# A graph network's first node pass: x laid out by groups of 32 features, products with U on 32-row quarters of TensorE

**Trace summary.** How to read it: one execution, slowest core, us unless ns; L and a number is a source line. 1 busy time by engine, 2 the same in 40 slices (tenths; PEclk the granted TensorE clock), 3 DMA queues, 4 the chain that set the end, 5 groups by cost and what they waited for, 6 DMA issues and landing times. The chain is left out here.

```text
span 7668.2 us, 165249 instructions
## 1 busy us (share of the span) xinstructions
PE 6424.5 (84%) x39804; PEld 5440.3 (71%) x39804; DVE 5150.4 (67%) x18465; ACT 3627.2 (47%) x10102; POOL 4633.5 (60%) x3930
## 2 busy tenths in 40 slices
PE   8899999999979888888879888888889888888800
PEld 8888888888868766666668766677678666777700
DVE  3399999999968766666668644444468544444478
ACT  3377777777768522222258522222268422222255
POOL 1255656656532488888842488888832578788811
PEclk9999999999989999989889999988989889898855
DMA  7533333333347544444457544444457544444477
GB/s 201 167 70 70 70 71 71 70 71 74 70 134 257 166 73 72 73 71 73 72 147 255 160 74 74 74 75 75 75 180 256 125 74 74 73 75 75 74 246 264
DMA packets 693264, 866.64 MB, mean 113 GB/s; under 512 B 241162, under 2 KB 481774, under 8 KB 693190
## 3 DMA queue, kind: packets, MB, share of 16 engines
q0 software_dynamic: 363776, 514.66, 34.2%
q1 hardware_dynamic: 329126, 350.82, 16.3%
q10 hardware_dynamic: 288, 0.33, 0.0%
HBM read 446.63 MB, written 418.76 MB: 113 GB/s over the span
## 5 line engine op out<-in xcount | busy, mean ns | idle before, releaser
L766 PE MATMUL c_p_z<-s_c_same_b,s_c_mid 128*128 128x256 f32 x3528 | 1307.9, 458 | 339.1 <-DVE s_c_mid L730 336.2
L619 POOL DMA_INDIRECT base<-s_c_out,s_c_slot x784 | 1286.9, 1641 | 275.7 <-issue 236.5
L647 ACT COPY s_c_zt<-c_p_z 128x768 f32<-128x768 f32 x588 | 470.0, 799 | 2018.2 <-PE c_p_z L767 2018.2
L608 POOL DMA_INDIRECT s_c_rows<-table,s_c_from_index x1176 | 1184.0, 1007 | 386.8 <-issue 355.5
L285 POOL DMA_INDIRECT base<-a_out,a_slot x392 | 648.9, 1655 | 636.2 <-PE a_p_xd L467 451.7
L779 PE MATMUL c_p_out<-w_c_out,s_c_zt 128*128 128x160 f32 (+3 forms) x7056 | 1001.5, 295 | 2.3 <-ACT s_c_out L658 1.7
L766 PEld LDWEIGHTS c_p_z<-s_c_same_b,s_c_mid 128*128 128x128 f32 x3528 | 626.2, 222 | 507.6 <-DVE s_c_mid L730 463.1
L779 PEld LDWEIGHTS c_p_out<-w_c_out,s_c_zt 128*128 128x128 f32 x7056 | 964.1, 204 | 2.9 <-ACT s_c_out L658 2.0
L330 ACT ACTIVATE a_prod<-a_tb,a_attr 128x160 f32<-128x160 f32 x3136 | 938.9, 418 | 18.3 <-PE a_tb L452 18.3
L767 PEld LDWEIGHTS c_p_z<-s_c_same_a,s_c_mid 128*128 128x128 f32 x3528 | 793.3, 225 | 144.8
L1160 PE MATMUL n_p_o<-w_node_a,s_n_xta 128*128 128x256 f32 x2352 | 782.4, 414 | 36.8 <-ACT s_n_tout L1022 28.4
(11 more groups left out here) (146 smaller groups left out, 15830.2 us busy)
## 6 DMA issues: line engine op xcount, KB each, us to landing
s_n_src<-base SPq DMA_DIRECT2D x392, 320.0 KB, 3.2
base<-s_n_bout POOLq DMA_DIRECT2D x294, 320.0 KB, 2.5
table<-s_n_tout POOLq DMA_DIRECT2D x294, 320.0 KB, 3.4
s_c_target_row<-dst_row SPq DMA_DIRECT2D x294, 256.0 KB, 3.2
acc<-w_zeros SPq DMA_DIRECT2D x49, 648.0 KB
s_n_agg<-acc SPq DMA_DIRECT2D x98, 324.0 KB, 3.6
f_src<-x SPq DMA_DIRECT2D x98, 322.0 KB, 3.3
base<-f_bout POOLq DMA_DIRECT2D x98, 320.0 KB, 4.0
```

Of the source, the lines that this page charges most:

```text
L608: pool.indirect_dma_start(rows[:, j, t, :], None, table, bass.IndirectOffsetOnAxis(ap=from_index[:, c, 2 * r + t:2 * r + t + 1], axis=0)). ...
L619: pool.indirect_dma_start(acc, bass.IndirectOffsetOnAxis(ap=slot[:, j % 4, t:t + 1], axis=0), out[:, j % 2, t, :], None, compute_op=ALU.ad ...
L647: nc.scalar.copy(zt[:, j % 2, :, :].rearrange("p k e -> p (k e)"), p_z[j % 2][:, 0:6 * P]).then_inc(z_copied, 1)
L766: nc.tensor.matmul(z, mid[:, s, 1, k, :], same_b[:, s, :], start=True, stop=False)
```

**Old kernel.**

| what | value |
|---|---|
| three runs | 7670.7, 7671.01, 7675.52 us |
| median | 7671.01 us |
| profiled execution, own time | 7669.84 us |
| its span | 7668.2 us |
| mean granted TensorE clock | 0.915 of full |
| busy share of the span: PE, PEld, DVE, ACT, POOL | 84%, 71%, 67%, 47%, 60% |
| first_pass, first to last product of the trace | about 31 to 329 us |

**Computes.**

```python
def _L0_gnn_ref(node_features, edge_index, edge_attr_tensor, ..., Wm, bm, Wu, bu):
    ...
    agg = jax.ops.segment_sum(messages, row, num_segments=N_NODES)
    upd = jnp.concatenate([node_features, agg], axis=-1) @ Wu + bu
    return node_features + upd
```

**Change tried.** The host gives x a second time, as `x_segments`: for each partition the four nodes' features stand in five groups, each with 32 features of the four nodes (128 columns). One transpose of a group puts 32 features of node block t on partitions 32t to 32t+31. A quad takes five transposes; the products are 20 matmuls of 32 rows, five accumulated for each of the four blocks, with the four blocks on four quarters of the array's rows. U lies four times over the partitions. Transposed tiles have one PSUM bank each in place of two, products use six banks in turn, one block each, VectorE adds the bias block by block, and the SBUF rings have three buffers.

```diff
-            nc.vector.scalar_tensor_tensor(w["u_a"][:, 0:P], w["ident"][:, :], 2.0, w["u_a"][:, 0:P], ALU.mult,
-                                           ALU.add).then_inc(folded, 1)
...
+            nc.vector.tensor_reduce(w["ident4"][:, :], w["ident"][:, :].rearrange("p (t k) -> p k t", t=4), mybir.AxisListType.X,
+                                    ALU.add).then_inc(ident4, 1)
+            dve.wait_ge(ident4, 1)
+            for s in range(SEGS):
+                part = w["u"][:, s * D + s * NV:s * D + (s + 1) * NV]
+                nc.vector.scalar_tensor_tensor(part, w["ident4"][:, :], 2.0, part, ALU.mult, ALU.add).then_inc(folded, 1)
...
+    ring, banks = 3, 6
...
-        src = sb("src", [P, RING, 4, XW])
-        xta = sb("xta", [P, 2, 4 * P])
-        xtb = sb("xtb", [P, 2, 4 * P])
-        bout = sb("bout", [P, 2, 4, D])
-        p_ta = [pb(f"p_ta{k}") for k in range(2)]
-        p_tb = [pb(f"p_tb{k}") for k in range(2)]
-        p_u = [pb(f"p_u{k}") for k in range(4)]
+        src = sb("src", [P, ring, SEGS, P])
+        xta = sb("xta", [P, ring, 4 * P])
+        xtb = sb("xtb", [P, ring, P])
+        bout = sb("bout", [P, ring, 4, D])
+        p_ta, p_tb = pb("p_ta"), pb("p_tb")
+        p_u = [pb(f"p_u{k}") for k in range(banks)]
...
-                nc.scalar.copy(xtb[:, c % 2, :], p_tb[c % 2][:, :]).then_inc(t_copied, 1)
+                nc.scalar.copy(xtb[:, c, :], p_tb[:, 0:P]).then_inc(t_copied, 1)
...
-                for h in range(2):
-                    dve.wait_ge(u_ready, 2 * q + h + 1)
-                    o = p_u[2 * (c % 2) + h][:, 0:2 * D].rearrange("p (t c) -> p t c", t=2)
-                    nc.vector.tensor_tensor(bout[:, c % 2, 2 * h:2 * h + 2, :], o,
-                                            w["u_bias"][:, :].unsqueeze(1).to_broadcast([P, 2, D]), ALU.add).then_inc(base_done, 1)
+                for t in range(4):
+                    dve.wait_ge(u_ready, 4 * q + t + 1)
+                    nc.vector.tensor_tensor(bout[:, c, t, :], p_u[(4 * c + t) % banks][:, 0:D], w["u_bias"][:, :],
+                                            ALU.add).then_inc(base_done, 1)
...
-                need(pe, t_copied, q - 1)
+                need(pe, t_copied, q)
                 pe.wait_ge(loaded[c], 16 * (i + 1))
-                for t in range(4):
-                    nc.tensor.transpose(p_ta[c % 2][:, t * P:(t + 1) * P], src[:, c, t, 0:P], w["ident"][:, :])
-                    last = nc.tensor.transpose(p_tb[c % 2][:, t * P:(t + 1) * P], src[:, c, t, D - P:D], w["ident"][:, :])
+                for s in range(SEGS):
+                    out = p_ta[:, s * P:(s + 1) * P] if s < 4 else p_tb[:, 0:P]
+                    last = nc.tensor.transpose(out, src[:, c, s, :], w["ident"][:, :])
                 last.then_inc(t_ready, 1)
...
-                for h in range(2):
-                    need(pe, base_done, 2 * (q - 2) + h + 1)
-                    for t in (2 * h, 2 * h + 1):
-                        o = p_u[2 * (c % 2) + h][:, (t % 2) * D:(t % 2 + 1) * D]
-                        nc.tensor.matmul(o, xta[:, c % 2, t * P:(t + 1) * P], w["u_a"][:, :], start=True, stop=False)
-                        last = nc.tensor.matmul(o, xtb[:, c % 2, t * P:(t + 1) * P], w["u_b"][:, :], start=False, stop=True)
-                    last.then_inc(u_ready, 1)
+                for s in range(SEGS):
+                    for t in range(4):
+                        rows = slice(t * NV, (t + 1) * NV)
+                        if s == 0:
+                            need(pe, base_done, 4 * q + t + 1 - banks)
+                        xt = xta[rows, c, s * P:(s + 1) * P] if s < 4 else xtb[rows, c, :]
+                        last = nc.tensor.matmul(p_u[(4 * c + t) % banks][:, 0:D], xt, w["u"][rows, s * D:(s + 1) * D],
+                                                start=(s == 0), stop=(s == SEGS - 1))
+                        if s == SEGS - 1:
+                            last.then_inc(u_ready, 1)
...
-        first_pass(nc, w, dram["x"], bases[0])
+        first_pass(nc, w, dram["x_segments"], bases[0])
...
+    d["x_segments"] = d["x"][:, :D].reshape(QUADS, P, 4, SEGS, NV).transpose(0, 1, 3, 2, 4).reshape(QUADS * P, 4 * D)
...
+    d["u"] = np.tile(u.reshape(SEGS, NV, D).transpose(1, 0, 2).reshape(NV, SEGS * D), (4, 1))
```

More of the change, by code:

```diff
@@ L26 @@
 XW = D + 1
+SEGS = D // NV
 SPARE = PADDED
@@ L73, in prepare @@
         loaded, ready, folded, masks, mm = (sem(n) for n in ("w_loaded", "w_ready", "w_folded", "w_masks", "w_product"))
+        ident4 = sem("w_ident4")
         out_folded, mm2, l0_folded = sem("w_out_folded"), sem("w_product2"), sem("w_l0_folded")
@@ L105, in _ @@
             dve.wait_ge(masks, 1)
-            nc.vector.scalar_tensor_tensor(w["u_a"][:, 0:P], w["ident"][:, :], 2.0, w["u_a"][:, 0:P], ALU.mult,
-                                           ALU.add).then_inc(folded, 1)
-            nc.vector.scalar_tensor_tensor(w["u_b"][P - NV:, P:D], w["ident"][P - NV:, P - NV:], 2.0, w["u_b"][P - NV:, P:D],
-                                           ALU.mult, ALU.add).then_inc(folded, 1)
+            nc.vector.tensor_reduce(w["ident4"][:, :], w["ident"][:, :].rearrange("p (t k) -> p k t", t=4), mybir.AxisListType.X,
[4 more added lines that the diff above has]
+                nc.vector.scalar_tensor_tensor(part, w["ident4"][:, :], 2.0, part, ALU.mult, ALU.add).then_inc(folded, 1)
             dve.wait_ge(mm, 1)
@@ L145, in _ @@
             pool.wait_ge(masks, 1)
-            pool.wait_ge(folded, len(w["factors"]) + 2)
+            pool.wait_ge(folded, len(w["factors"]) + SEGS)
             pool.wait_ge(l0_folded, 1)
@@ L826, in first_pass @@
 def first_pass(nc, w, x, base):
+    ring, banks = 3, 6
+    last_turn = -(-QUADS // ring) - 1
     with ExitStack() as ctx:
@@ L831, in first_pass, with at_quad, quad_turns, turn @@
         pb = lambda name: ctx.enter_context(nc.psum_tensor("f_" + name, [P, 512], F32))
-        src = sb("src", [P, RING, 4, XW])
-        xta = sb("xta", [P, 2, 4 * P])
-        xtb = sb("xtb", [P, 2, 4 * P])
-        bout = sb("bout", [P, 2, 4, D])
-        p_ta = [pb(f"p_ta{k}") for k in range(2)]
-        p_tb = [pb(f"p_tb{k}") for k in range(2)]
-        p_u = [pb(f"p_u{k}") for k in range(4)]
-        loaded = [sem(f"loaded{c}") for c in range(RING)]
-        stored = [sem(f"stored{c}") for c in range(2)]
+        src = sb("src", [P, ring, SEGS, P])
[4 more added lines that the diff above has]
+        p_u = [pb(f"p_u{k}") for k in range(banks)]
+        loaded = [sem(f"loaded{c}") for c in range(ring)]
+        stored = [sem(f"stored{c}") for c in range(ring)]
         t_ready, t_copied, u_ready, base_done = sem("t_ready"), sem("t_copied"), sem("u_ready"), sem("base_done")
         block = ctx.enter_context(nc.Block())
+        def at_quad(i, c):
+            i, c = i + c // ring, c % ring
+            q = ring * i + c
+            if isinstance(q, int) and not 0 <= q < QUADS:
+                return None
+            return i, c, q
+        def quad_turns(eng, step):
+            def turn(i):
+                for c in range(ring):
+                    step(i, c)
+            turn(-1)
+            turn(0)
+            with eng.Fori(1, last_turn - 1) as i:
+                turn(i)
+            turn(last_turn - 1)
+            turn(last_turn)
+            turn(last_turn + 1)
         @block.sync
@@ L848, in step @@
             def step(i, c):
-                at = quad(i, c + 4)
+                at = at_quad(i, c + ring)
                 if at is None:
@@ L852, in step @@
                 i, c, q = at
-                need(sp, t_ready, q - 3)
+                need(sp, t_ready, q - ring + 1)
                 sp.nop(nofuse=True)
[L855 to L858, removed]
+                sp.dma_start(src[:, c].rearrange("p s k -> p (s k)"), x[bass.ds(q * P, P), :]).then_inc(loaded[c], 16)
+            quad_turns(sp, step)
+            for c in range(ring):
+                sp.wait_ge(stored[c], 16 * len(range(c, QUADS, ring)))
         @block.gpsimd
@@ L862, in step @@
             def step(i, c):
-                at = quad(i, c - 1)
+                at = at_quad(i, c - 1)
                 if at is None:
@@ L866, in step @@
                 i, c, q = at
-                pool.wait_ge(base_done, 2 * q + 2)
+                pool.wait_ge(base_done, 4 * q + 4)
                 pool.nop(nofuse=True)
-                pool.dma_start(quad_rows(base, q), flat(bout, c % 2)).then_inc(stored[c % 2], 16)
-            node_turns(pool, step)
+                pool.dma_start(quad_rows(base, q), flat(bout, c)).then_inc(stored[c], 16)
+            quad_turns(pool, step)
         @block.scalar
@@ L874, in step @@
             def step(i, c):
-                at = quad(i, c)
+                at = at_quad(i, c)
                 if at is None:
@@ L878, in step @@
                 i, c, q = at
-                need(act, u_ready, 2 * q - 2)
+                need(act, u_ready, 4 * q - 8)
                 act.wait_ge(t_ready, q + 1)
```

(40 more changed lines are left out.)

**Effect.** Faster: a run takes 0.95% less time than it did.

| what | before | after |
|---|---|---|
| median of four runs | 7673.27 us | 7600.26 us |
| lowest to highest | 7670.7 to 7675.66 us | 7597.91 to 7600.78 us |
| ratio, 95% interval | | 0.9905 (0.989 to 0.992) |
| profiled execution, own time | 7669.84 us | 7600.09 us |
| first_pass, first to last transpose | 27.9 to 324.8 us | 27.7 to 249.7 us |

The kernel is 73.0 us faster by the medians. In the two traces the pass itself is 74.9 us shorter (296.9 against 222.0 us from its first transpose to its last start). Other stages differ by some microseconds either way between two single executions: the first transpose after the edge stage of layer 0 comes 80.4 us earlier (2216.3 and 2135.9 us), the last one of the node passes 71.3 us earlier (5996.9 and 5925.6 us).

The account below looks back on a forecast made before the run. Transfers were to bind the changed pass at 2.28 us a turn, above TensorE's 2.15; taken as 2.3 us, 0.74 less, times 98 turns: minus 73 us, with about 1 us more preparation. Forecast 7599 us, range 7575 to 7648.

Parts of the forecast that it names:

- Quarters overlap as halves do: Products in the changed pass: four quarter passes fit one 160-column pass, ten rounds of 0.136 to 0.15 us, 1.36 to 1.5 us.
- Five transposes for eight, minus 0.33 us: TensorE's transposes in a turn: five in place of eight at 0.109 us each, 0.55 us in all, minus 0.33 us.
- Some 0.2 us stay bare: Before a turn's last block: its first product waits for two VectorE adds of the previous turn, some 0.2 us uncovered.
- Then the transfers bind: DMA in the changed pass: 655 KB a turn at 287 GB/s makes 2.28 us, above TensorE's 2.15 us.
- The two small terms: Preparation loads 0.25 MB more, about 1 us; double buffers that became one hide behind the products.
- TensorE's sum: TensorE's turn: products and transposes 1.9 to 2.05 us, with some 0.2 us bare about 2.15 us.
- The way to the other side: Products: quarters don't overlap, from serial issue or weight loads; turn 6 us, kernel near 7960 us; chance of slower 0.11.

**Why the prediction was right, and where its steps failed.**

**The measured outcome and its cause.** The kernel fell from 7673.27 to 7600.26 us because products on the four quarters of the array run at the same time, so that a round of four quarter passes takes the 0.136 us of one full-array pass. The 160 features are five groups of 32, so four node blocks need ten such rounds in place of 16 full-array passes. A turn of four node blocks went from 3.04 to 2.27 us: 40 quarter passes take 1.36 us where 16 full-array passes took 2.18, five transposes take 0.55 us where eight took 0.87, and 0.36 us came on top for two changes between full array and quarters. With 97 turns from first to last transpose the pass shortened by 74.9 us. The deeper rings had no idle time of TensorE to take away: before the change its matmuls and its weight loads each filled 60.00 of 60.00 us between 60 and 120 us. No run changed the rings alone.

**Quarters overlap as halves do: right, shown.** The prediction took from two 64-row passes of another stage, 0.03 us apart, that four starts just fit one 160-column pass, 0.136 to 0.15 us a round. A round measures 0.136 us, and there was more room than the prediction thought: the four start within 0.02 us of each other. Giving TensorE the same products one quarter after itself took 8.26 us from first product to next transposes, two quarters by turns 4.75 us, four by turns 2.70 us, at TensorE's lower level, 1.2 GHz, but for the end of the last. At that level a round took 0.27 us with one, two or four quarters in it, and so did one full-array pass. The Trainium skill, "TensorEngine Tiling (Array Packing)", Key Properties, says that different tiles can load weights and multiply in parallel; these times agree.

**The clock: not in the prediction, and no part of the 73 us.** Both kernels stood at the lower level until about 33 us and then at the higher one, 2.4 GHz (transposes 421, then 273 ns). With one or two quarters by turns TensorE stayed at the lower level through the pass (421 ns), and the kernel took 8302.67 and 7967.94 us; so these two times hold the order and the level together. How long those two orders would take at the higher level was not measured.

**Five transposes for eight, minus 0.33 us: in line with the trace.** They still start 0.11 us apart, but for the first two after a change. The share was read from the traces; no run put the three transposes back.

**"Some 0.2 us stay bare" for the adds: failed.** The prediction let the last block's first product wait for two adds. With adds of 32 columns in place of 160, done before the products begin, the idle 0.17 us stayed and the kernel took 7599.71 us. What stands there is the change from full array to quarters, and another stands where the transposes begin again. One small quarter product put between two transposes, two more changes a turn, lengthened the turn from 2.27 to 2.75 us and the kernel to 7647.69 us; about 0.13 us of that is the second small pass behind the first, the rest is the two changes. The prediction had no such term; it is worth 0.36 us a turn, a third of what the other two terms save (1.14 us). The Trainium skill, "TensorEngine Tiling (Array Packing)", Key Properties, says that a change of tiling mode drains TensorE. The trace agrees, with 0.17 us of idle weight loads at each of the turn's two changes.

**"Then the transfers bind", 2.28 us a turn: failed.** The pass does run at 289 GB/s, next to the 287 of the last pass from which the prediction took its bound, but no engine waits for a transfer. With x loaded at two fifths of its size after the first three quads, the rate fell to 203 GB/s and the kernel took 7599.08 us, the turn 2.27 us. TensorE's own sequence sets the turn.

**The two small terms.** The extra load in the preparation, put at about 1 us, does not show: the first transpose begins at 27.9 us before and 27.7 us after. The single PSUM banks for transposed tiles do hide behind the products, as predicted: ScalarE's last copy of a turn ends at 153.25 us, and the transposes that overwrite those banks begin at 153.96 us.

So the forecast of 7599 us against 7600.26 rests in part on luck: TensorE's sum came out at 2.15 us because 0.36 us of changes were left out and 0.2 us of waiting for adds, which is not there, stood in for a part of them, and a bound by transfers that does not act brought it back to 2.28. Had the prediction kept to its TensorE sum, it would have said about 7671 - 98 x 0.89 = 7584 us.

**The way to the other side.** That quarters might not overlap, a turn of 6 us at the pace of full-array passes before, did not come about. The order of the two product loops decides it: one quarter after itself made a turn of 9.5 us, at the lower level.

**What to carry to other kernels.**

Products with few rows paid here when neighbours in TensorE's queue stood on different quarters; check it in a trace by the distance of their starts, and order the loops so that the quarter changes fastest. Count every change between full array and quarters as lost time, here about 0.18 us, and gather work of one kind between changes. A stage that reaches the highest transfer rate seen elsewhere, or a releaser that a row names, is not yet a bound: cut the bytes, or shorten the named instruction, and see whether the turn moves.

**What the runs showed of the hardware that was not expected.**

- A change between 128-row and 32-row work left TensorE's weight loads idle for 0.17 us in each direction of the turn; two more changes and two passes of 32 columns cost 0.48 us, of which the second small pass is about 0.13. Of those two added changes only the one to the quarter shows the 0.17 us; the small weight loads reach to 151.68 us, 0.04 us before the transposes' loads begin.
- Four passes on four quarters start within 0.02 us of each other; the next four follow 0.136 us later at the higher level and 0.27 us later at the lower.
- With one or two quarters by turns TensorE never left its lower level in 917 and 579 us of work without a gap in its matmul records (transposes 421 ns), while with four it left it in the first turn that has products (273 ns from then on). The granted clock in the profile read 1.00 in all three, so it did not tell the level.
- At the lower level one quarter after itself is 3.06 times as long as four by turns, not four times: the end of one block runs beside the beginning of the next.
- 0.9 of the DMA share at 289 GB/s was no bound: with 655 KB a turn the loads landed 4.1 us after issue (3.3 before), and TensorE waited for none of them between 60 and 240 us.
